# Moving a DRAM store behind two DMA transposes in SyncE's order

### What is the reference?

```python
def _layernorm(x, eps=1e-05):
    return (x - x.mean(-1)) / sqrt(x.var(-1) + eps)

def xattn(x, context, Wq, Wk, Wv, Wo, bo):        # 8 heads of 64
    q, k, v = x @ Wq, context @ Wk, context @ Wv
    attn = softmax(q @ k.T * 64 ** -0.5)          # by head
    return (attn @ v) @ Wo + bo

def ffn(x, gate_w, bias, W1, W3, W2, sw1, sw3, sw2):
    scores = sigmoid(X @ gate_w.T)                # 32 experts
    idx = top_k(scores + bias, 4)                 # at most 512 tokens an expert
    w = scores[idx] / sum(scores[idx])
    routed = sum over k of w_k * (silu(xe @ W1) * (xe @ W3)) @ W2
    shared = (silu(X @ sw1.T) * (X @ sw3.T)) @ sw2.T
    return routed + shared

x = x + xattn(_layernorm(x), ctx, ...)
x = x + ffn(_layernorm(x), ...)
```

### What was edited?

In every step of SyncE in which a tile is at X2, the two transposes of the normalised rows are issued first and the store of the rows behind them. The tail after the steps keeps its own order.

```diff
@@ def step(n):
                     t = at(n, X2)
                     if t is not None:
+                        turn_rows(t)
                         store_rows(t)
-                        turn_rows(t)
                     t = at(n, MIX)
                     if t is not None and t < FINAL - 1:
                         turn_probabilities(t)
```

### What does the profiler show before the change?

The page is one execution under the profiler, slowest core; times in us unless marked ns, Lnnn a source line. Parts: engine busy times, 40 slices in busy tenths (PEclk is TensorE's granted clock), DMA queues, the critical chain, the costliest instruction groups (busy, mean ns, idle before and its releaser), DMA issues.

```text
span 1757.9 us, 31933 instructions
## 1 busy us (share of the span) xinstructions
PE 1633.6 (93%) x9056; PEld 1020.9 (58%) x9056; DVE 1378.4 (78%) x3486; ACT 1066.2 (61%) x2368; POOL 1254.3 (71%) x1104
## 2 busy tenths in 40 slices
PE   5999999999999999999999999999659999999991
PEld 4666666566666666666666666655335555555550
DVE  4679988987998888798888879999736777777771
ACT  4776776767677676767767676776323444444440
POOL 2327777777777777777677777778677887777864
PEclk8999999999999999999999999999879999999996
DMA  8556776776777767668667666887549899988765
GB/s 255 146 133 161 193 158 175 160 179 159 161 187 165 171 173 169 155 161 194 166 159 172 169 158 160 189 211 163 116 130 302 159 174 192 182 204 153 107 88 72
DMA packets 474532, 293.75 MB, mean 167 GB/s; under 512 B 342643, under 2 KB 385397, under 8 KB 474356
## 3 DMA queue, kind: packets, MB, share of 16 engines
q1 hardware_dynamic: 429300, 239.03, 53.9%
q0 software_dynamic: 45056, 52.67, 18.9%
HBM read 135.06 MB, written 110.17 MB: 140 GB/s over the span
## 4 chain that ended last, share of the span: by engine, by line
PE 61%; issue 9%; DVE 8%; DMA 7%; ACT 5%; POOL 4%; SPq 4%; POOLq 0%; ACTq 0%; DVEq 0%
PE O_ps L500 14%; PE S_ps L485 13%; PE G_ps L527 5%; PE U_ps L527 5%; PE GE_ps L1559 4%; PE UE_ps L1559 4%; DMA out<-ye,idx_far 3%; PE YE_ps L1599 3%; PE PREP_ps L583 3%; POOL out L1534 2%; PE PREP_ps L566 2%; DMA pt_l<-p_l 2%; PE G_ps L537 2%; PE U_ps L537 2%; SPq L397 2%
## 5 line engine op out<-in xcount | busy, mean ns | idle before, releaser
L913 POOL DMA_INDIRECT slot_table<-tok_line,slot x480 | 509.5, 1062 | 131.9 <-issue 128.8
L922 POOL TENSOR_TENSOR xt_l<-xt,xt_h 128x512 fp32r<-128x512 f32 x128 | 164.7, 1287 | 158.6 <-ACT xt_h L758 158.6
L795 ACT ACTIVATE prob<-S_ps,rs 128x512 f32<-128x512 f32 x128 | 88.0, 688 | 255.8 <-DVE S_ps L1261 249.3
L485 PE MATMUL S_ps<-a_h,xt_h 128*128 128x512 f32 x512 | 212.3, 415 | 4.2 <-DVE m_l L1237 3.3
L500 PE MATMUL O_ps<-m_h,pt_h 128*128 128x512 f16 x512 | 196.4, 384 | 13.8 <-DMA pt_l<-p_l 13.4
L485 PE MATMUL S_ps<-a_h,xt_l 128*128 128x512 f32 x512 | 201.7, 394 | 0.0
L485 PE MATMUL S_ps<-a_l,xt_h 128*128 128x512 f32 x512 | 201.5, 394 | 0.0
L500 PE MATMUL O_ps<-m_l,pt_h 128*128 128x512 f16 x512 | 194.9, 381 | 0.0
L500 PE MATMUL O_ps<-m_h,pt_l 128*128 128x512 f16 x512 | 194.8, 380 | 0.0
L937 POOL TENSOR_TENSOR prob<-prob,rsum 128x512 f32<-128x512 f32 x128 | 135.6, 1060 | 76.8 <-DVE rsum L1292 70.6
L1534 POOL DMA_INDIRECT out<-ye,idx_far x80 | 125.9, 1574 | 51.0 <-issue 29.7
(11 more groups left out here) (245 smaller groups left out, 4769.9 us busy)
## 6 DMA issues: line engine op xcount, KB each, us to landing
xt<-in_xT SPq DMA_DIRECT2D x128, 256.0 KB
xr<-in_x SPq DMA_DIRECT2D x64, 512.0 KB, 3.8
x2aug<-x SPq DMA_DIRECT2D x128, 256.0 KB
out<-xr SPq DMA_DIRECT2D x64, 512.0 KB, 3.4
up_more<-in_w SPq DMA_DIRECT2D x36, 256.0 KB, 4.6
slot_table<-tok_line,slot POOLq DMA_INDIRECT x512, 2.7
up_w<-in_w SPq DMA_DIRECT2D x28, 256.0 KB, 5.0
down_more<-in_w SPq DMA_DIRECT2D x18, 256.0 KB, 6.4
```

The source lines that it names most:

```text
L485: last = pe.matmul(S_ps[t % 2][:, :], left[:, kc, :], right[:, b % 2, kc, :], start=(m == 0), stop=(m == 3 * KD - 1))
L795: act.activation(prob[:, t % 2, :, :], S_ps[t % 2][:, :].rearrange("p (h j) -> p h j", h=H), ACT.Exp, scale=rs[:, q % 2, 0, t % 2:t % 2 + ...
L913: pool.indirect_dma_start(table, bass.IndirectOffsetOnAxis(ap=slot[:, g % 2, i, q:q + 1], axis=0), tok_line[:, g % 2, i, :], None, bounds_ ...
L922: pool.tensor_tensor(xt_l[:, t % 2, :, :], xt[:, t % 2, :, :], xt_h[:, t % 2, :, :].bitcast(F32), ALU.subtract).then_inc(xt_lo, 1)
```

### What were the times without the change?

| | before |
|---|---|
| median of 3 runs | 1763.79 us (1762.83 to 1764.65) |
| profiled execution, its own time | 1759.64 us |
| profiled execution, span | 1757.9 us |
| PE (TensorE matmul) busy | 1633.6 us, 93% |
| DVE (VectorE) busy | 1378.4 us, 78% |
| ACT (ScalarE) busy | 1066.2 us, 61% |
| POOL (GpSimd) busy | 1254.3 us, 71% |
| 500 to 700 us: PE busy, granted clock | 200.00 us, 1.00 |
| 500 to 700 us: DMA share | 0.73 |
| chain that ended last: PE, DMA, SPq | 61%, 7%, 4% |

### What did the forecast say?

The prediction took TensorE to bound the kernel: 0.4 us in about 29 of 128 steps is 12 us, of which two thirds, 8 us, were taken, giving 1772 us, range 1763 to 1783.

### Did it help?

Run time went up by 0.64%.

| | before | after |
|---|---|---|
| median | 1763.68 us (1762.83 to 1767.17) | 1775.13 us (1773.59 to 1778.07) |
| ratio, with its 95% interval | | 1.0064 [1.0053, 1.0075] |
| profiled execution, span | 1757.9 us | 1770.6 us |
| chain that ended last: PE, DMA, SPq | 61%, 7%, 4% | 49%, 8%, 6% |

The kernel is 11.4 us slower. The instruction streams of TensorE, VectorE, ScalarE and GpSimd are the same in both kernels; only SyncE's order differs.

The account below looks back on a forecast made before the run.

Parts of the forecast that it names:

- TensorE bounds the kernel, and its holes for the transposed probabilities are what can grow.: TensorE, always busy from 500 to 700 us; mixing matmuls waited 8.1 + 3.3 us for the last transposed probabilities, 300 to 1100 us.
- The probabilities' transposes are issued some 0.4 us later.: SyncE: the store's issue, 0.33 us and a small gap, delays the first probabilities' transpose in nearly every step.
- 17 of 75 steps between 300 and 1100 us already wait and count in full, so 29 of 128.: TensorE's mixing: steps already waiting for the probabilities lose the full 0.4 us, about 29 of 128, giving 12 us.
- the 11.4 us of holes: TensorE's waits before mixing for the last transposed probabilities, 300 to 1100 us: 8.1 + 3.3 us, 17 times in all.
- Only steps that already wait count, and a third of these is shielded by other late engines.: 0.4 us vanish where TensorE has two microseconds of other work; of the 12 us elsewhere, two thirds are taken, 8 us.
- 8 us in all.: Whole predicted loss: two thirds of 12 us, for a forecast of 1772 us; chance of slower 0.63.
- The store's data lie directly in front of the probabilities' transposes.: DMA engines: the store's 256 KB now go directly in front of the last probabilities' transpose, which needs 2.91 us to land.
- the strongest way to a faster kernel: All four transposes finish sooner without store data ahead of the rows; holes shrink by a third, 1760 us; chance of faster 0.10.
- Nothing that moves forward is wanted earlier: Row transposes start no sooner, their readers come a step later, and the store's buffer is needed only two steps later.

### Why was the prediction right?

The main cause is the issue of the store in SyncE's serial train. Before the change it took 0.33 us a step (a step of the pipeline works on one tile in each stage) and was hidden: SyncE waited 0.31 us more behind it for the high part of the normalised rows, which it had to have for its next DMA. After it, the issue takes 0.57 us, with a gap of 0.10 us behind it, and stands directly ahead of the DMA transposes of the attention probabilities, where SyncE waits for nothing. TensorE's mixing matmuls read these. The train, the issues from the first row transpose to the last probabilities' transpose, grew from 5.26 to 5.86 us, the weight loads of the mixing matmuls waited 35.0 us instead of 20.5 us for its last member over the token stage (the first 1300 us), and the kernel went from 1763.68 to 1775.13 us.

- **TensorE bounds the kernel, and its holes for the transposed probabilities are what can grow.** Right. With the store put behind all four transposes the train was 5.24 us and the time 1762.81 us beside 1765.29 us of before, which is no measurable difference. With the old order and an added store of 32 KB between the row transposes and the probabilities' transposes it was 1775.32 us.
- **The probabilities' transposes are issued some 0.4 us later.** The mechanism was right and the size was off: 0.60 us in the median. The 0.33 us were read where SyncE had been idle before the store; in its new place, directly behind a transpose, the same issue took 0.57 us.
- **17 of 75 steps between 300 and 1100 us already wait and count in full, so 29 of 128.** Both halves were wrong. The 17 were 12 waits of the weight loads and 5 of the matmuls behind them, two engines' views of the same mixings (and so the 11.4 us of holes, 8.1 and 3.3 us, were counted double in part); and there are 83 steps in that stretch, of which 75 had a wait listed. So 12 of 83 steps waited, or about 18 of 128. Nor did the delay count in full in them: matched step by step, these 12 waited 3.0 us longer in all, 0.25 us each and not 0.60 us. Why no more is open.
- **Only steps that already wait count, and a third of these is shielded by other late engines.** The larger part of the loss came from steps that the sum had left out: 13 steps in that stretch that had not waited before now waited 7.6 us. Against that, other waits of the same weight loads shrank by 3.8 us over the token stage. Together the waits of the weight loads grew by 10.7 us, and the last mixing came 10.6 us later.
- **8 us in all.** Measured 11.4 us. The issue was taken too small, the steps that wait too many and their growth too large, and the new waits not at all, so the errors partly cancelled: that 1772 us was only 3 us low is in part luck.
- **The store's data lie directly in front of the probabilities' transposes.** This was named as a further cost, and the opposite, a gain from four transposes without the store's data ahead of them, as the strongest way to a faster kernel. Neither shows. A spare store of 256 KB in that place gave the ratio 1.0056, one of 32 KB 1.0057, and the store's data behind all transposes 0.9990.
- **Nothing that moves forward is wanted earlier.** Right: the row transposes started no sooner, as they waited for their source in either order, and no run gained from it. That the store lands later cost nothing that can be measured, since the kernel that issued it last of all took 1762.81 us.

Of 0.60 us a step, only 0.08 us reached the time: over the same 83 tiles between 300 and 1100 us the step went from 9.58 to 9.67 us (from the starts of the row transposes), 6.9 us in all. In some 58 of the 83 steps the weight loads wait for the last transposed probabilities neither before nor after.

### What carries over to other kernels?

An issue in an in-order DMA queue costs nothing where the queue would have waited anyway, and it cost nothing here behind the last transfer of the step that a busy engine waits for. Before moving a DMA, look which wait it fills now and which train it will stand in, and take its issue time from a row in the new surroundings (behind a busy queue), not from the old place. When the train's end is what a busy engine waits for, count the steps that already wait and those that come within the delay of waiting, on one engine only. Their number times the delay came out too high here: 12 and 13 of 83 steps, times 0.60 us, give 15 us, and 6.9 us were lost.

### What did the runs show of the hardware that was not expected?

The time that SyncE's queue needs for one and the same store depends on what it did just before. Between 300 and 1100 us, issued after a pause of 0.2 us or more it took 0.33 us (median of 75 before the change), directly behind another plain DMA 0.43 to 0.52 us (8 before the change), and directly behind a transpose 0.57 us (median of 83 after the change, and the same behind the last transpose with the store put behind all four). Spare stores of 32 KB showed it within one kernel: 81 directly behind a transpose took 0.58 us (median), and the 2 that came 0.34 and 0.36 us after it took 0.33 us. The load of an input tile by the same queue took 0.53 us directly behind a transpose (median of 20 before the change) and 0.33 us in the 2 cases with a pause of 0.4 us; but with the small spare store added the 2 loads after such a pause took 0.51 and 1.23 us, so that a pause alone doesn't settle it.

The bytes don't enter: 32 KB and 256 KB from 128 partitions both took 0.58 us to issue (medians). The Trainium skill, in "Perfetto Trace Analysis", section "DMA Instruction — HWDGE (DVE, Sync)", says that the profiled time of such an instruction covers a wait for the descriptor generator, its use and the semaphore push, and not the movement of data. These rows agree with it. Whether the extra 0.24 us are that wait, for the transpose just issued, no run here shows.

Nor did the order of the data matter at this load. With a DMA share of 0.72 to 0.80, 256 KB issued 0.68 us ahead of a transpose, on whose successor TensorE waits, made no difference in time that can be measured beside 32 KB.
